# Third layer: the stream turned straight out of x_tok, and the order inside a slot written anew

## The chip, the cores and the metric

One Trainium2 chip, one core. The time is the device time of one launch in microseconds (us); less is better.

## The reference

Four cross-attention layers run one after the other on x (16 sequences of 64 tokens, width 256), in float32. The change lies in the fourth of them, which the kernel counts as number 3 (layers 0, 1, 2, 3) and which the change's description calls the third. Cut to what matters:

```python
# hidden_state: the stream after layer 2, 16 x 64 x 256; encoder_hidden_state: the context, the same shape
q = hidden_state @ Wq + bq                       # 32 heads of 8, in 8 groups of 4
k = encoder_hidden_state @ Wk + bk               # 8 heads of 8
v = encoder_hidden_state @ Wv + bv
scores = jnp.einsum('bkgld,bksd->bkgls', q, k) * scale + mask
attn = jax.nn.softmax(scores, axis=-1)
out = jnp.einsum('bkgls,bksd->bkgld', attn, v)   # back to 64 x 256
out = out @ Wo + bo
x = out + hidden_state
return layernorm(x) * gamma + beta
```

## The kernel before

Two sequences make one tile of 128 tokens, so there are 8 tiles. Two tiles, u = 0 and u = 1, are in flight at a time, so layer 3 takes TRIPS = 4 trips i = 0 to 3. A tile has four units of 128 x 512 probabilities; a trip has UNITS = 8 units, and two units make a half h (0 to 3). Halves 0 and 1 belong to tile u = 0, halves 2 and 3 to tile u = 1.

Each engine has a program of its own, written out by hand as slots k = 0 to 7 of a trip; the engines meet only at semaphores. An engine runs its list strictly in order, so an operation that waits holds up all that stands behind it. For one half the work goes through the engines like this:

- TensorE `scores3` (line 1391): 8 products into banks 0 to 3 of PSUM. There is one such buffer, so the next scores wait until VectorE has read both units (`s3_masked`).
- VectorE `half3`: `mask3` twice (line 1797), then `maxima3` (line 1804).
- GpSimd `less_max3` (line 1137), twice.
- ScalarE `exps3` (line 1636), twice.
- TensorE `turn3` (line 1402): four 128 x 128 transposes into bank 4, the only buffer. ScalarE `keep_turned3` (line 1642) copies it out, and the next turn waits for that copy.
- TensorE `values3` (lines 1419 and 1425): 16 + 8 small products for one half.

Once per tile there are, besides: `turn_stream3` (TensorE, line 1368: two transposes of the stream), `keep_stream3` (ScalarE, line 1623), `project_queries3` (TensorE, line 1375) and `keep_queries3` (ScalarE, line 1630), for the tile one trip ahead; `normalise3` (VectorE, lines 1816 and 1818: a reciprocal and a product, which gives attT), `out_project3` (TensorE, line 1439), `finish3` (VectorE, lines 1826 to 1832, the first of which writes `res`), and after that GpSimd `deviation3`, ScalarE `normalise_rows3` (line 1648), GpSimd `deliver3` and the store. Bank 7 is shared by the turned stream, the queries and the output projection; so `turn_stream3` waits, among others, for `q3_kept` of the other tile and, from trip 2's tiles on, for `res3_made` of the tile that used the bank before.

On TensorE the slots run ahead: slot k turns unit k + 2 and, when k is even, makes the scores of half k/2 + 3 (units past the trip's end belong to the next trip). VectorE's order per trip is: half3 in the even slots, `normalise3(i-1, 1)` in slot 1, `finish3(i-1, 1)` in slot 3, `normalise3(i, 0)` in slot 5, `finish3(i, 0)` in slot 7.

The stream lies in `x_tok`, one row of 256 per token and tile. TensorE does not read it there: SyncE's `load3` copies a tile by DMA into `x3_ring[:, u, :]`. The profile cuts digits from names, and shows x3_ring as x_ring, b_x3T as psum, q2 as q. `each_trip` writes trip 0 and trip 3 out, and runs trips 1 and 2 as one hardware loop.

Of the kernel before, what the change touches and what calls it, by code (L numbers as in the profile page):

```python
# [29 lines left out]
P = 128  # L30
B, S, H = 16, 64, 256
# [28 lines left out]
def each_trip(engine, body):  # L60


    body(0)
    with engine.Fori(1, TRIPS - 1) as i:
        body(i)
    body(TRIPS - 1)


def is_first(i):
    return isinstance(i, int) and i == 0  # L70


def is_last(i):
    return isinstance(i, int) and i == TRIPS - 1
# [22 lines left out]
def build(nc, a, out):  # L97
    ctx = ExitStack()
    with ctx:
# [3 lines left out]
        def sb(name, shape, dt=F32):  # L103
            return ctx.enter_context(nc.sbuf_tensor(name, shape, dt))
# [81 lines left out]
        ring = sb("ring", [P, SLOTS, KT, BT, 2, S])  # L186
        x_flat = sb("x_flat", [P, SLOTS, KT, BT, S])
        v2 = sb("v2", [P, SLOTS, BT, L2_HEADS // 2, 4, L2_D])
        x3_ring = sb("x3_ring", [P, SLOTS, H])
        k3z = sb("k3z", [P, SLOTS, BT, GROUPS, S])  # L190
        ring2_in = [nc.alloc_semaphore(name=f"ring2_in{u}") for u in range(SLOTS)]
        x3_in = [nc.alloc_semaphore(name=f"x3_in{u}") for u in range(SLOTS)]
        k3z_made = [nc.alloc_semaphore(name=f"k3z_made{u}") for u in range(SLOTS)]
        zero2 = nc.alloc_semaphore(name="zero2")

# [779 lines left out]
        with nc.Block() as block:  # L975
            @block.sync
            def _(sp):
                def trip(i):
                    for u in range(SLOTS if not is_first(i) else 0):
                        sp.wait_ge(v2_made[u], i)  # L980
                        sp.dma_start(ring[:, u, :, :, :, :], hT[:, SLOTS * i + u, :, :, :, :]).then_inc(ring2_in[u], 16)
                        sp.dma_start(x_flat[:, u, :, :, :], hT[:, SLOTS * i + u, :, :, 1, :]).then_inc(ring2_in[u], 16)

                each_trip(sp, trip)

                def load_values3(i, u):
                    if not is_first(i):
                        sp.wait_ge(o3_made[u], i)
                    sp.dma_start(v3z[:, u, :, :, :, :], v3[:, bass.ds(BT * (SLOTS * i + u), BT), :, :, :]).then_inc(v3z_in[u], 16)

                def load3(i, u):
                    if not is_first(i):
                        sp.wait_ge(x3T_made[u], i)
                    sp.dma_start(x3_ring[:, u, :], x_tok[:, SLOTS * i + u, :]).then_inc(x3_in[u], 16)

                def store3(i, u):
                    sp.wait_ge(result_made[u], i + 1)
                    sp.dma_start(out[SLOTS * i + u, :, :], result[:, u, :]).then_inc(stored[u], 16)

                for u in range(SLOTS):  # L1000
                    load_values3(0, u)
                for u in range(SLOTS):
                    sp.wait_ge(x3_kept[u], 1)
                    load3(0, u)

                def trip3(i):
                    if not is_last(i):
                        load3(i + 1, 0)
                        load3(i + 1, 1)
                    if not is_first(i):  # L1010
                        store3(i - 1, 0)
                    if not is_last(i):
                        load_values3(i + 1, 0)
                    if not is_first(i):
                        store3(i - 1, 1)
                    if not is_last(i):
                        load_values3(i + 1, 1)

                each_trip(sp, trip3)
                store3(TRIPS - 1, 0)  # L1020
                store3(TRIPS - 1, 1)
                for u in range(SLOTS):
                    sp.wait_ge(stored[u], 16 * TRIPS)
# [149 lines left out]
            def _(pe):  # L1173
# [183 lines left out]
                    last.then_inc(down_made[u], 1)  # L1357

                def turn_stream3(i, u):
                    pe.wait_ge(x3_in[u], 16 * (i + 1))  # L1360
                    if u or not is_first(i):
                        pe.wait_ge(q3_kept[1 - u], i + u)
                    else:
                        pe.wait_ge(yT_kept[1], TRIPS)
                    if not is_early(i):
                        pe.wait_ge(res3_made[u], i - 1)
                    for k in range(KT):
                        last = nc.tensor.transpose(b_x3T[:, k * P:(k + 1) * P], x3_ring[:, u, k * P:(k + 1) * P], ident[:, :])
                    last.then_inc(x3T_made[u], 1)

                def project_queries3(i, u):
# [33 lines left out]
                def values3(i, h):  # L1405
                    u, m = h // KT, h % KT
                    if m == 0:
                        pe.wait_ge(v3z_in[u], 16 * (i + 1))
                        if not is_first(i):
                            pe.wait_ge(att3_made[u], i)  # L1410
                        else:
                            pe.wait_ge((x3_kept[1], v2_kept[1])[u], TRIPS)
                    for p in range(2):
                        pe.wait_ge(p3T_kept[(2 * h + p) % UT], reached(i, 2 * h + p))

                    for b in range(BT):
                        for p in range(2):
                            for r in range(QUARTERS):
                                nc.tensor.matmul(
                                    b_o3[u][r * GROUPS * L3_D:(r + 1) * GROUPS * L3_D, m * P + b * S:m * P + (b + 1) * S],  # L1420
                                    v3z[:, u, b, r % 2, 2 * p:2 * p + 2, :], pT[:, 2 * h + p, r, b * S:(b + 1) * S],
                                    start=(p == 0), stop=(p == 1))
                    for p in range(2):
                        for r in range(QUARTERS):
                            last = nc.tensor.matmul(b_sum3[u][r * GROUPS * L3_D:(r + 1) * GROUPS * L3_D, m * P:(m + 1) * P],
                                                    ones3[:, p, :, :], pT[:, 2 * h + p, r, :], start=(p == 0), stop=(p == 1))
                    if m == KT - 1:
                        last.then_inc(o3_made[u], 1)
# [15 lines left out]
                def slot3(i, k):  # L1444
                    after = not is_last(i)
                    h = k // 2
                    if k % 2:
                        values3(i, h)
                    if k + 2 < UNITS:
                        turn3(i, k + 2)  # L1450
                    elif after:
                        turn3(i + 1, k + 2 - UNITS)
                    if k == 2 and not is_first(i):
                        out_project3(i - 1, 1)
                    if k == 6:
                        out_project3(i, 0)
                    if k % 2 == 0 and h + 3 < HALVES:
                        scores3(i, h + 3)
                    elif k % 2 == 0 and after:
                        scores3(i + 1, h + 3 - HALVES)  # L1460
                    if after and k == 0:
                        turn_stream3(i + 1, 0)
                    if after and k == 1:
                        project_queries3(i + 1, 0)
                    if after and k == 4:
                        turn_stream3(i + 1, 1)
                    if after and k == 5:
                        project_queries3(i + 1, 1)

                def trip3(i):  # L1470
                    if is_first(i):
# [24 lines left out]
                    down(i, 1)  # L1496

                each_trip(pe, mlp_trip)
                each_trip(pe, trip3)
                out_project3(TRIPS - 1, 1)  # L1500

            @block.scalar
            def _(act):
# [146 lines left out]

                def slot3(i, k):
                    after = not is_last(i)
                    if after and k == 1:
                        keep_stream3(i + 1, 0)
                    if after and k == 2:
                        keep_queries3(i + 1, 0)
                    if after and k == 5:
                        keep_stream3(i + 1, 1)
                    if after and k == 6:
                        keep_queries3(i + 1, 1)  # L1660
                    if k + 4 < UNITS:
                        exps3(i, k + 4)
                    elif after:
                        exps3(i + 1, k + 4 - UNITS)
                    if k + 2 < UNITS:
                        keep_turned3(i, k + 2)
                    elif after:
                        keep_turned3(i + 1, k + 2 - UNITS)
                    if k == 1 and not is_first(i):
                        normalise_rows3(i - 1, 0)  # L1670
                    if k == 5 and not is_first(i):
                        normalise_rows3(i - 1, 1)
# [256 lines left out]
```

## Time and profile before

| | |
|---|---|
| median of 3 runs | 361.64 us (360.63 to 361.91) |
| profiled execution | 361.46 us, of which the span is 359.6 us |
| granted TensorE clock, mean | 0.968 |
| busy share of the span | TensorE 87%, weight loads 71%, VectorE 56%, ScalarE 49%, GpSimd 33% |
| layer 3 alone | about 266 us to the end |

The span reaches from the first to the last instruction of the profiled execution; 1.9 us of its time lie around it. Busy shares are means over four layers with different limits, so what matters for this change is read from the stretch of layer 3.

### The profile page before, as it was taken

The page shows a single profiled execution, that of the slowest core. Times are in us where ns is not written, and L with a number is a line of the kernel's source. Part 1 is how long each engine was busy: PE and PEld are TensorE (multiplying, and loading weights), DVE is VectorE, ACT ScalarE, POOL GpSimd, SP SyncE. Part 2 cuts the span into 40 slices and gives each one's busy share as a digit, 9 for nine tenths or more (in the row PEclk, how much of TensorE's full clock was granted, in tenths as well). Part 3 has the DMA queues.
Part 4 walks back from the last instruction along what each step waited for, and adds up shares of the span by engine and source line. Part 5 has one row for each costly group of instructions (what it writes and reads, how often), then busy time and mean ns, then how long its engine had stood idle before and what let it go on. Part 6 is the DMA issues. An engine that isn't in the chain of part 4 may idle for free.

```text
span 359.6 us, 9912 instructions
## 1 busy us (share of the span) xinstructions
PE 312.5 (87%) x3824; PEld 255.3 (71%) x3824; DVE 201.6 (56%) x428; ACT 176.5 (49%) x458; POOL 119.0 (33%) x214
## 2 busy tenths in 40 slices
PE   8899988899968999999999699999977787677671
PEld 7788877799957687787877488888855555455350
DVE  4587886445550676686768530000056777668852
ACT  2556554245532676676667451320436645446431
POOL 4400131000003412444234321011037656667644
PEclk9999998999986999999999999999999999989996
DMA  3941186013400201110100000000000011100001
GB/s 88 283 188 41 31 265 144 0 45 75 132 16 1 76 16 47 46 46 31 44 0 3 2 2 31 0 0 0 16 15 2 16 46 34 59 15 15 31 16 44
DMA packets 23730, 17.63 MB, mean 49 GB/s; under 512 B 15056, under 2 KB 21472, under 8 KB 23696
## 3 DMA queue, kind: packets, MB, share of 16 engines
q1 hardware_dynamic: 22784, 13.64, 13.1%
q0 software_dynamic: 912, 3.52, 2.9%
q8 instruction: 23, 0.38, 0.4%
q14 instruction: 11, 0.09, 0.1%
HBM read 8.77 MB, written 1.05 MB: 27 GB/s over the span
## 4 chain that ended last, share of the span: by engine, by line
PE 46%; issue 7%; DVE 7%; POOL 5%; ACT 3%; POOLq 0%; DVEq 0%
PE psum L1355 8%; PE psum L1340 8%; PE psum L1227 5%; PE psum L1180 5%; PE psum L1244 4%; PE psum L1200 3%; PE psum L1218 3%; PE psum L1439 2%; PE psum L1259 2%; POOL sc L1137 2%; PE psum L1193 2%; DVE rsum L1816 2%; PE psum L1391 2%; DVE sc L1797 2%; PE psum L1402 2%
## 5 line engine op out<-in xcount | busy, mean ns | idle before, releaser
L1137 POOL TENSOR_TENSOR sc<-sc,nmax 128x512 f32<-128x512 f32 x32 | 32.7, 1042 | 23.2 <-DVE nmax L1804 23.2
L1715 DVE TENSOR_REDUCE nmax<-psum 128x8 f32<-128x1024 f32 x16 | 19.6, 1225 | 23.6 <-PE psum L1218 23.6
L1797 DVE TENSOR_TENSOR sc<-psum,ff_mask 128x512 f32<-128x512 f32 x32 | 20.6, 686 | 19.6 <-PE psum L1391 18.4
L1615 ACT ACTIVATE gT<-psum,columns 128x256 f32<-128x256 f32 x32 | 13.4, 470 | 33.4 <-PE psum L1340 33.4
L1402 PE MATMUL psum<-ident,sc 128*128 128x128 f32 x128 | 20.4, 282 | 10.8 <-ACT pT L1642 8.6
L1860 DVE TENSOR_TENSOR x_tok<-psum,x_tok 128x256 f32<-128x256 f32 (+1 forms) x8 | 3.4, 425 | 45.6 <-PE psum L1355 45.6
L1545 ACT COPY pT<-psum 128x512 f32<-128x512 f32 x32 | 18.7, 585 | 20.7 <-PE psum L1227 20.6
L1340 PE MATMUL psum<-yT,mlp_w 128*128 128x256 f32 (+1 forms) x128 | 28.6, 379 | 0.0
L1355 PE MATMUL psum<-mlp_w,gT 128*128 128x256 f32 x128 | 28.6, 380 | 0.0
L1642 ACT COPY pT<-psum 128x512 f32<-128x512 f32 x32 | 18.5, 578 | 19.4 <-PE psum L1402 19.3
L1355 PEld LDWEIGHTS psum<-mlp_w,gT 128*128 128x128 f32 x128 | 24.1, 190 | 3.5 <-issue 0.4
L1636 ACT ACTIVATE sc<-sc 128x512 f32<-128x512 f32 x32 | 20.2, 633 | 12.9 <-POOL sc L1137 12.9
L1340 PEld LDWEIGHTS psum<-yT,mlp_w 128*128 128x128 f32 x128 | 24.2, 190 | 3.2
L1402 PEld LDWEIGHTS psum<-ident,sc 128*128 128x128 f32 x128 | 13.4, 140 | 16.9 <-issue 13.0
L1032 POOL TENSOR_TENSOR kz<-keys,columns 128x512 f32<-128x512 f32 x16 | 16.3, 1042 | 21.4 <-DVE keys L1709 21.4
L1539 ACT ACTIVATE sc<-sc 128x512 f32<-128x512 f32 x32 | 20.2, 632 | 5.0 <-DVE sc L1724 4.4
L1724 DVE TENSOR_TENSOR sc<-psum,nmax 128x512 f32<-128x512 f32 x32 | 20.6, 686 | 0.9
L647 ACT ACTIVATE p<-psum,nmax 128x256 f32<-128x256 f32 x32 | 14.8, 469 | 12.8 <-DVE nmax L784 12.8
L1227 PE MATMUL psum<-ident,sc 128*128 128x128 f32 x128 | 20.8, 285 | 0.1
L1107 POOL TENSOR_TENSOR hT<-x_tok,rows_in 128x256 f32<-128x256 f32 (+1 forms) x8 | 5.1, 634 | 46.0 <-DVE x_tok L1860 46.0
L437 PE MATMUL psum<-mm,mn 128*128 128x256 f32 x64 | 18.4, 412 | 2.1 <-ACT mm L637 2.1
L1038 POOL COPY blank<-key_flags 128x128 int32<-128x128 int32 (+1 forms) x8 | 2.1, 290 | 54.0 <-POOLq L116 54.0
(173 smaller groups left out, 753.3 us busy)
## 6 DMA issues: line engine op xcount, KB each, us to landing
mlp_w<-in_mlp_w SPq DMA_DIRECT2D x2, 1024.0 KB, 8.5
ring<-hT SPq DMA_DIRECT2D x8, 256.0 KB, 2.4
squares<-in_squares POOLq DMA_DIRECT2D x1, 1536.0 KB, 11.3
x_ring<-in_x SPq DMA_DIRECT2D x8, 128.0 KB, 2.1
c_ring<-in_ctx SPq DMA_DIRECT2D x8, 128.0 KB, 2.1
l_weights<-in_l_weights POOLq DMA_DIRECT2D x1, 1024.0 KB, 5.9
c_ring<-hT SPq DMA_DIRECT2D x8, 128.0 KB, 2.3
x_ring<-hT SPq DMA_DIRECT2D x8, 128.0 KB, 2.3
```

The source lines that it names most:

```text
L1137: nc.gpsimd.tensor_tensor(s, s, spread(nmax[:, h, p * KVH:(p + 1) * KVH], 2, S), ALU.add)\
L1227: last = nc.tensor.transpose(b_p2T[:, r * P:(r + 1) * P], sc[:, k, r, :], ident[:, :])
L1340: last = nc.tensor.matmul(b_up[j][:, f * TOK:(f + 1) * TOK], mlp_w1[:, k, (2 * j + f) * P:(2 * j + f + 1) * P], yT[:, k, bass.ds(i * TOK, ...
L1355: last = nc.tensor.matmul(b_down[u][:, 0:H], gT[:, f, u * P:(u + 1) * P], mlp_w2[:, f, :], start=(f == 0), stop=(f == FT - 1))
L1402: last = nc.tensor.transpose(b_p3T[:, r * P:(r + 1) * P], sc[:, k, r, :], ident[:, :])
L1539: nc.scalar.activation(sc[:, k, :, :], sc[:, k, :, :], ACT.Exp).then_inc(p2_made[k % UT], 1)
L1545: nc.scalar.copy(pT[:, k, :, :], b_p2T.rearrange("p (r n) -> p r n", r=QUARTERS)).then_inc(p2T_kept[k % UT], 1)
L1636: nc.scalar.activation(sc[:, k, :, :], sc[:, k, :, :], ACT.Exp).then_inc(p3_made[k % UT], 1)
L1642: nc.scalar.copy(pT[:, k, :, :], b_p3T.rearrange("p (r n) -> p r n", r=QUARTERS)).then_inc(p3T_kept[k % UT], 1)
L1715: nc.vector.reduce_max(nmax[:, h, 0:KVH].rearrange("p (r o) -> p r o", o=2), b_s2.rearrange("p r (o n) -> p r o n", o=2), AX.X, negate=Tru ...
L1724: nc.vector.tensor_tensor(sc[:, k, :, :], b_s2[:, :, p * P:(p + 1) * P], spread(nmax[:, h, p:KVH:2], 2, P), ALU.add).then_inc(s2_less[k % ...
L1797: nc.vector.tensor_tensor(sc[:, k, :, :].rearrange("p r (g n) -> p r g n", g=2), b_s3[:, :, p * P:(p + 1) * P].rearrange("p r (g n) -> p r ...
```

## The change

`x3_ring`, its semaphores and the DMA copy are gone. `turn_stream3` reads `x_tok` itself; since that address depends on the trip, TensorE's four trips of layer 3 are all written out, and the hardware loop remains on the other engines. And the order inside TensorE's slots is new, as are ScalarE's two places for the stream and the queries. VectorE's and GpSimd's lists are unchanged.

```diff
-                def load3(i, u):
-                    if not is_first(i):
-                        sp.wait_ge(x3T_made[u], i)
-                    sp.dma_start(x3_ring[:, u, :], x_tok[:, SLOTS * i + u, :]).then_inc(x3_in[u], 16)
...
                 def trip3(i):
-                    if not is_last(i):
-                        load3(i + 1, 0)
-                        load3(i + 1, 1)
...
                 def turn_stream3(i, u):
-                    pe.wait_ge(x3_in[u], 16 * (i + 1))
+                    pe.wait_ge(x3_kept[u], 1 if is_first(i) else TRIPS)
                     if u or not is_first(i):
                         pe.wait_ge(q3_kept[1 - u], i + u)
...
                     for k in range(KT):
-                        last = nc.tensor.transpose(b_x3T[:, k * P:(k + 1) * P], x3_ring[:, u, k * P:(k + 1) * P], ident[:, :])
+                        last = nc.tensor.transpose(b_x3T[:, k * P:(k + 1) * P], x_tok[:, SLOTS * i + u, k * P:(k + 1) * P], ident[:, :])
...
                 def slot3(i, k):
                     after = not is_last(i)
                     h = k // 2
-                    if k % 2:
-                        values3(i, h)
+                    if after and k == 0:
+                        turn_stream3(i + 1, 0)
+                    if after and k == 4:
+                        turn_stream3(i + 1, 1)
                     if k + 2 < UNITS:
                         turn3(i, k + 2)
                     elif after:
                         turn3(i + 1, k + 2 - UNITS)
+                    if k % 2:
+                        values3(i, h)
+                    elif h + 3 < HALVES:
+                        scores3(i, h + 3)
+                    elif after:
+                        scores3(i + 1, h + 3 - HALVES)
+                    if after and k == 0:
+                        project_queries3(i + 1, 0)
+                    if after and k == 4:
+                        project_queries3(i + 1, 1)
                     if k == 2 and not is_first(i):
                         out_project3(i - 1, 1)
                     if k == 6:
                         out_project3(i, 0)
-                    if k % 2 == 0 and h + 3 < HALVES:
-                        scores3(i, h + 3)
-                    elif k % 2 == 0 and after:
-                        scores3(i + 1, h + 3 - HALVES)
-                    if after and k == 0:
-                        turn_stream3(i + 1, 0)
-                    if after and k == 1:
-                        project_queries3(i + 1, 0)
-                    if after and k == 4:
-                        turn_stream3(i + 1, 1)
-                    if after and k == 5:
-                        project_queries3(i + 1, 1)
...
-                each_trip(pe, trip3)
+                for i in range(TRIPS):
+                    trip3(i)
...
@@ ScalarE @@
                 def slot3(i, k):
                     after = not is_last(i)
+                    if after and k == 0:
+                        keep_stream3(i + 1, 0)
                     if after and k == 1:
-                        keep_stream3(i + 1, 0)
-                    if after and k == 2:
                         keep_queries3(i + 1, 0)
+                    if after and k == 4:
+                        keep_stream3(i + 1, 1)
                     if after and k == 5:
-                        keep_stream3(i + 1, 1)
-                    if after and k == 6:
                         keep_queries3(i + 1, 1)
```

How this reads in the program. TensorE before, inside the loop (trips 1 and 2), from the output projection of slot 2 to the one of slot 6; 1391 is the scores, 1402 a turn, 1419 and 1425 the values of a half, 1368 the stream, 1375 the queries' projection, 1439 the output projection:

```order
L1439 MATMUL psum<-squares,attT 128x256 x2
L1384 REGISTER_ALU
L1391 MATMUL psum<-k3z,q2 64x256 x8
L1419 MATMUL psum<-pT,v3z 32x64 x16
L1425 MATMUL psum<-pT,ones3 32x128 x8
L1402 MATMUL psum<-ident,sc 128x128 x8
L1384 REGISTER_ALU
L1391 MATMUL psum<-k3z,q2 64x256 x8
L1368 MATMUL psum<-ident,x3_ring 128x128 x2
L1419 MATMUL psum<-pT,v3z 32x64 x16
L1425 MATMUL psum<-pT,ones3 32x128 x8
L1402 MATMUL psum<-ident,sc 128x128 x4
```

TensorE in the changed kernel, from the output projection of slot 2 to the scores of slot 6; the lines have moved by 14: 1377 is the scores, 1388 a turn, 1405 and 1411 the values, 1354 the stream, 1361 the queries' projection, 1425 the output projection:

```order
L1425 MATMUL psum<-squares,attT 128x256 x2
L1388 MATMUL psum<-ident,sc 128x128 x4
L1405 MATMUL psum<-pT,v3z 32x64 x16
L1411 MATMUL psum<-pT,ones3 32x128 x8
L1354 MATMUL psum<-ident,x_tok 128x128 x2
L1388 MATMUL psum<-ident,sc 128x128 x4
L1377 MATMUL psum<-k3z,q2 64x256 x8
L1361 MATMUL psum<-x3T,squares 128x128 x4
L1388 MATMUL psum<-ident,sc 128x128 x4
L1405 MATMUL psum<-pT,v3z 32x64 x16
L1411 MATMUL psum<-pT,ones3 32x128 x8
```

What moved: the scores stood behind the output projection and now stand ahead of it; two turns stood back to back (the x8 row) behind the values, and now a turn stands on each side of them; the stream stood behind the scores of slots 0 and 4, and now opens those slots.

## Rows read from the trace of the kernel before

**Rows 1.** Busy times in a trip: us, then each engine's busy us (x instructions).

```profile
291.56:311.00 19.44, 15.36 (x312) 10.76 (x312) 14.47 (x24) 10.84 (x23) 14.98 (x24) 1.00 0.10 34
```

**Rows 2.** Waits, 272 to 351 us: engine, line, released by, total us, times, longest.

```profile
PE psum L1402 <- ACT pT L1642: 8.6, 12, 1.0
...
PE psum L1439 <- DVE attT L1818: 7.5, 5, 1.8
...
PE psum L1368 <- DMA x_ring<-x_tok: 0.8, 2, 0.5
```

**Rows 3.** Timeline, half a trip: start, us, engine, line, operation, [idle before, releaser].

```profile
297.37 0.42 DVE L1818 TENSOR_TENSOR attT<-psum,rsum 128x256 f32<-128x256 f32 x1
...
297.85 1.13 PE L1439 MATMUL psum<-squares,attT 128*128 128x256 f32 x4 [1.33 <-DVE attT L1818]
...
298.91 0.69 PE L1391 MATMUL psum<-k3z,q 32*64 32x256 f32 x16
...
299.53 0.65 PE L1419 MATMUL psum<-pT,v3z 128*32 128x64 f32 x32
...
299.92 1.29 DVE L1797 TENSOR_TENSOR sc<-psum,ff_mask 128x512 f32<-128x512 f32 x2 [2.12 <-PE psum L1391]
...
300.55 0.66 PE L1402 MATMUL psum<-ident,sc 128*128 128x128 f32 x4
...
301.25 0.59 ACT L1642 COPY pT<-psum 128x512 f32<-128x512 f32 x1 [2.16 <-PE psum L1402]
...
301.98 0.63 PE L1402 MATMUL psum<-ident,sc 128*128 128x128 f32 x4 [0.77 <-ACT pT L1642]
...
302.38 0.41 DVE L1826 TENSOR_TENSOR res<-psum,hT 128x256 f32<-128x256 f32 x1
...
302.54 0.69 PE L1391 MATMUL psum<-k3z,q 32*64 32x256 f32 x16
...
303.15 0.44 PE L1368 MATMUL psum<-ident,x_ring 128*128 128x128 f32 x2
...
303.39 1.27 DVE L1797 TENSOR_TENSOR sc<-psum,ff_mask 128x512 f32<-128x512 f32 x2
...
303.52 0.65 PE L1419 MATMUL psum<-pT,v3z 128*32 128x64 f32 x32
...
304.70 1.22 DVE L1804 TENSOR_REDUCE nmax<-sc 128x16 f32<-128x1024 f32 x1
...
305.33 1.06 PE L1375 MATMUL psum<-x3T,squares 128*128 128x128 f32 x8
...
305.83 1.75 DVE L1816 RECIPROCAL rsum<-psum 128x256 f32<-128x256 f32 x1
...
306.26 0.63 PE L1402 MATMUL psum<-ident,sc 128*128 128x128 f32 x4
...
307.61 0.42 DVE L1818 TENSOR_TENSOR attT<-psum,rsum 128x256 f32<-128x256 f32 x1
...
308.34 1.10 PE L1439 MATMUL psum<-squares,attT 128*128 128x256 f32 x4 [1.45 <-ACT q L1630]
```

**Rows 4.** Timeline, TensorE's output projections of the other half trips.

```profile
287.44 1.13 PE L1439 MATMUL psum<-squares,attT 128*128 128x256 f32 x4 [1.38 <-DVE attT L1818]
...
319.47 1.94 PE L1439 MATMUL psum<-squares,attT 128*128 128x256 f32 x4 [1.82 <-DVE attT L1818]
...
331.23 1.13 PE L1439 MATMUL psum<-squares,attT 128*128 128x256 f32 x4 [1.45 <-DVE attT L1818]
...
341.65 1.13 PE L1439 MATMUL psum<-squares,attT 128*128 128x256 f32 x4 [1.49 <-DVE attT L1818]
```

**Rows 5.** Busy times, 320 to 324 us, in the columns of rows 1 (the granted clock is 0.62).

```profile
320.00:324.00 4.00, 4.00 (x71) 2.31 (x69) 1.19 (x2) 0.08 (x1) 0.64 (x2) 0.62 0.09 33
```

**Rows 6.** Timeline, TensorE's two turns on either side of the loop's branch back.

```profile
311.01 0.66 PE L1402 MATMUL psum<-ident,sc 128*128 128x128 f32 x4
...
312.43 0.63 PE L1402 MATMUL psum<-ident,sc 128*128 128x128 f32 x4 [0.77 <-ACT pT L1642]
```

More of the change, by code:

```diff
@@ L188, in build @@
         v2 = sb("v2", [P, SLOTS, BT, L2_HEADS // 2, 4, L2_D])
-        x3_ring = sb("x3_ring", [P, SLOTS, H])
         k3z = sb("k3z", [P, SLOTS, BT, GROUPS, S])
         ring2_in = [nc.alloc_semaphore(name=f"ring2_in{u}") for u in range(SLOTS)]
-        x3_in = [nc.alloc_semaphore(name=f"x3_in{u}") for u in range(SLOTS)]
         k3z_made = [nc.alloc_semaphore(name=f"k3z_made{u}") for u in range(SLOTS)]
@@ L1001, in _ @@
                     load_values3(0, u)
-                for u in range(SLOTS):
-                    sp.wait_ge(x3_kept[u], 1)
-                    load3(0, u)
                 def trip3(i):
-                    if not is_last(i):
-                        load3(i + 1, 0)
-                        load3(i + 1, 1)
                     if not is_first(i):
```

## The prediction, made before the changed kernel ran

> **What bounds the kernel now.** The page comes first: TensorE has the greatest busy share, but that is a mean over four layers, and only the last is touched. So the second view is the busy time of one trip of that layer, trip 1 [rows 1]: in 19.44 us TensorE works 15.36, GpSimd 14.98, VectorE 14.47, ScalarE 10.84. Nobody is full. A layer in which three engines are at three quarters is bound by a loop of waits among them, and the table of waits says which: TensorE's turns wait 8.6 us for ScalarE's copy out of bank 4, and its output projections 7.5 us for VectorE's attT; the DMA into x3_ring costs TensorE only 0.8 us over two waits [rows 2]. The removed ring alone is therefore worth at most 0.8 us.
>
> The third view is the timeline of half a trip, one tile's share of the work [rows 3]. I call the scores of slots 2 and 6 B, and those of slots 0 and 4 A. From one output projection at 297.85 to the next at 308.34 the chain that closes is: output projection 1.06 (to 298.91), scores B 0.62 (to 299.53), values 1.02 (to 300.55), a turn and ScalarE's copy of it 0.70 + 0.73 (to 301.98), the second turn 0.56 (to 302.54, where scores A start), until VectorE masks A 0.85 (303.39), two masks 1.31 (304.70), the maximum 1.13 (305.83), the reciprocal 1.78 (307.61), attT and the step to TensorE 0.73 (308.34). The sum is 10.49. Half of it TensorE waits for VectorE, and half of it VectorE waits for TensorE: its mask of B at 299.92 comes after 2.12 us of idleness, because B is queued behind the output projection, which itself waits for attT, though B needs nothing from it. That false order is what the trace shows to be dear.
>
> **The change, part by part.** *Scores ahead of the output projection.* B no longer stands behind the wait for attT. Let 0 be the start of VectorE's attT. TensorE: output projection at 0.48 (297.37 to 297.85), turn at 1.54, values at 2.10, free at 3.12. VectorE does not wait for B now: mask B at 0.45, maximum at 1.76, `res` at 2.89 (the steps 1.31 and 1.13 as above), and `res` takes 0.41, so 3.30. Two strands that stood in a row now run side by side.
>
> *The stream opens the slot.* Before, it stood behind scores A and cost the loop nothing; now its 0.37 (303.15 to 303.52) is ahead of them, and so is its wait for `res3_made`. Counting every instruction of the step: two transposes, no DMA. It may start at 3.36 (3.30 and 0.06 for the semaphore, an estimate), which is 0.24 after TensorE is free. Behind it: a turn 0.56, so scores A start at 4.29. What is queued behind the waiting stream is thus exactly the turn and A, and VectorE waits for A.
>
> *The turns parted by values and scores.* Before, a pair of turns met the copy between them: 0.70 + 0.73 for 0.56 of work, 0.87 lost in the loop per half trip. Now a half's values (1.02) or the scores stand between two turns, and these cover most of the 1.43. If that cover fails (ScalarE late with a copy), 0.4 to 0.9 comes back at that turn.
>
> *From A to the next attT.* Mask A begins 1.01 after scores A when VectorE is idle (298.91 to 299.92), and 0.85 was seen at 302.54; I take 1.01, as VectorE will be idle. Then 1.31, 1.13 and 1.78: mask A 5.30, maximum 6.61, reciprocal 7.74, attT 9.52. The new period is 9.52 us against 10.49. With 0.85 it would be 9.36; with 0.3 more on the stream's wait, 9.82.
>
> *The queries close the slot.* The projection (0.93, from 305.33 to 306.26) follows scores A. From A to B there are scores 0.61, projection 0.93, turn 0.56, values 1.02, turn 0.56, together 3.68: B starts at 7.97 and can be masked at 8.98, and VectorE wants it at 9.97. The slack is 1.0 us; within it the projection, 0.93, costs nothing. Without that cover it costs 0.93 a half trip. ScalarE's x3T copy is wanted 1.54 after the stream starts; its moved steps are the same work in another slot, and ScalarE is idle for 44% of the trip [rows 1]: nothing. TensorE's own work in a period, with both scores, is about 7.9 us, so it does not become the bound.
>
> *The loop written out.* On TensorE the turn after the branch back comes 1.42 us after the one before it (311.01 to 312.43, [rows 6]), and the like pair inside a trip takes 1.43 (300.55 to 301.98, [rows 3]). So the branch costs TensorE nothing here, and I count nothing; the bound on the other side is the 0.77 of idleness in front of that turn. The Trainium skill says otherwise in "Runtime: NRT & Kernel Launch", section "Instruction fetch mechanics": a taken branch breaks the sequential fetch and stalls the engine, and unrolling avoids it, whereas straight code streams in hidden. By that rule the sum would gain a stall more; the row of TensorE does not agree with it.
>
> *SyncE.* Two DMA issues a trip and their waits go from its queue; loads of v3z and the stores were never waited for by a computing engine in [rows 2], so nothing.
>
> **The sum.** From the first output projection at 287.44 to the one at 341.65 are five half trips, 54.21 us [rows 4]. Two of them are long: 308.34 to 319.47 took 11.13, and 319.47 to 331.23 took 11.76, in which the granted clock fell (0.62 over 320 to 324, [rows 5]), to TensorE's lower level of 1.2 GHz in part, after TensorE had been idle for 1.82 us. In the changed kernel four are full, 4 x 9.52 = 38.1, and the fifth has neither stream nor projection: turn at 3.12, A at 3.68, mask 4.69, maximum 6.00, reciprocal 7.13, attT 8.91. Together 47.0, a gain of 7.2. Of this 1.3 (11.76 less 10.49) is the clock and 0.6 (11.13 less 10.49) a hitch whose like should fall into VectorE's new idle time before mask A. Ahead of 287.44 the slots fill, and behind 341.65 the last slots end on the same reciprocals and projections: nothing for either. The stream's wait and TensorE meet within 0.24 us of each other, and where two strands are that near I choose to add 0.1 a period, 0.5. So the gain is 6.7: 361.46 - 6.7 = 354.8 us. The profiled execution is within 0.2 of the median 361.64, so the forecast stands for the median too.
>
> **The rivals.** *The low clock comes all the same.* In the last trip TensorE waits some 2 us before its output projection (period 8.91, own work about 6, two waits), longer than the 1.82 after which the clock fell before; in the full periods it waits about 1.4, as before 297.85 (1.33) where it did not fall. Price 1.3: 356.1 us. *Little of it arrives.* The false order is gone, but the stream's new wait for `res` and ScalarE's copies give it back, and only the DMA wait falls: 361.46 - 0.8 = 360.7. Against it: `res` was written at 302.38, between B's maximum and A's mask, so no later than VectorE's own list allows. *Slower.* One mechanism: scores B late behind the projection. B has 1.0 us of slack; each us beyond lengthens every period. Before's mean is 54.21 / 5 = 10.84, so B must be 2.3 us later than worked out to lose all, 2.7 to be slower by a measurable amount. Two turns between A and B that wait 1.0 each (the longest in [rows 2]) and a projection that waits about 0.9 for ScalarE behind an exponential give 2.9: period 11.4, and 361.46 + 2.9 = 364.3 us. For it: all three depend on ScalarE's order, and the copies now stand behind `keep_stream3`, which waits for the stream. Against it: ScalarE is the least busy. *The branch rule.* If writing out the loop does save a stall, at most the 0.77 above: 354.0.
>
> **How the numbers follow.** The forecast's own case has 0.58 (353.6 to 356.0), the clock 0.21 (to 357.5), little 0.09, slower 0.09, the branch rule 0.03. Within 0.5%, 1.8 us, a measurement of this kernel can't tell a change. Faster: 0.58 + 0.21 + 0.03 = 0.82; same 0.09; slower 0.09. The range reaches from 353.0 (mask A at 0.85, and no added 0.5) up to 358.5, halfway to the case of little gain.
>
> **What would show it.** In the timeline after: output projections about 9.5 us apart, the last pair 8.9; the scores of slots 2 and 6 ahead of them by about 1.5 us and no idle time on VectorE between attT and the mask of B; about 1 us of it before the mask of A; the stream's transposes released by VectorE's `res`, by 0.2 to 0.3; "turn waits for ScalarE's copy" cut from 8.6 to under 4 us. I am wrong if the mask of B still waits for TensorE, if ScalarE releases the projection, or if the periods are over 10 us.

## The result and the profile after

The changed kernel takes 352.71 us (median of 4 runs, 351.86 to 353.42); the kernel before, timed beside it, 361.77. The ratio is 0.974, 95% interval 0.9701 to 0.9779: 2.6% faster, 9.1 us. The forecast was 354.8, the range 353.0 to 358.5: the sign and the mechanism came as forecast, the size lies 0.3 us outside the range. The profiled execution took 352.03 us with a span of 350.2. A ratio leaves out a run that took over 1.5% more than the fastest of its kernel; among all the runs below that is one, of scores_first (363.44 us).

First TensorE's waits in layer 3, 266 to 343 us, in the columns of [rows 2]:

```profile
PE psum L1425 <- DVE attT L1805: 7.5, 7, 2.3
PE psum L1388 <- ACT pT L1629: 5.8, 10, 1.0
...
PE psum L1354 <- DVE res L1813: 1.1, 4, 0.3
```

The turns' waits for ScalarE fell from 8.6 to 5.8 us, the DMA's are gone, and a new one is there, the stream's for `res`, 1.1 us in four. The output projection still waits 7.5 us for attT, but the scores no longer stand behind it. The timeline shows that, half a trip in the form of [rows 3] (1425 output projection, 1388 turn, 1354 stream, 1377 scores; VectorE 1784 mask, 1805 attT, 1813 res):

```profile
294.98 0.42 DVE L1805 TENSOR_TENSOR attT<-psum,rsum 128x256 f32<-128x256 f32 x1
...
295.32 1.28 DVE L1784 TENSOR_TENSOR sc<-psum,ff_mask 128x512 f32<-128x512 f32 x2
...
295.46 1.13 PE L1425 MATMUL psum<-squares,attT 128*128 128x256 f32 x4 [0.91 <-DVE attT L1805]
...
297.77 0.41 DVE L1813 TENSOR_TENSOR res<-psum,hT 128x256 f32<-128x256 f32 x1
...
298.33 0.41 PE L1354 MATMUL psum<-ident,x_tok 128*128 128x128 f32 x2 [0.29 <-DVE res L1813]
...
298.58 0.60 PE L1388 MATMUL psum<-ident,sc 128*128 128x128 f32 x4
...
299.11 0.69 PE L1377 MATMUL psum<-k3z,q 32*64 32x256 f32 x16
...
299.90 1.29 DVE L1784 TENSOR_TENSOR sc<-psum,ff_mask 128x512 f32<-128x512 f32 x2 [1.04 <-PE psum L1377]
...
303.24 0.69 PE L1377 MATMUL psum<-k3z,q 32*64 32x256 f32 x16
...
304.14 0.42 DVE L1805 TENSOR_TENSOR attT<-psum,rsum 128x256 f32<-128x256 f32 x1
...
304.62 1.13 PE L1425 MATMUL psum<-squares,attT 128*128 128x256 f32 x4 [0.69 <-DVE attT L1805]
```

The scores of slot 6 (the second half's) start at 303.24, 1.38 us ahead of the projection; the mask of the second half follows attT at once (294.98, 295.32), where it came after 2.12 us of idleness before. VectorE is now idle once a period, 1.04 us, ahead of the first half's mask. The stretch from 294.98 to 304.14 is 9.16 us.

Busy times of one period, in the columns of [rows 1]: TensorE 7.84 in 9.16 us, VectorE 7.94, with the clock at 1.00.

```profile
295.46:304.62 9.16, 7.84 (x158) 5.68 (x158) 7.94 (x13) 5.75 (x14) 7.54 (x13) 1.00 0.10 31
```

Output projections start at 286.07, 295.46, 304.62, 314.02, 323.19 and 331.81; the first and the last of them:

```profile
286.07 1.13 PE L1425 MATMUL psum<-squares,attT 128*128 128x256 f32 x4 [0.29 <-DVE attT L1805]
...
331.81 1.13 PE L1425 MATMUL psum<-squares,attT 128*128 128x256 f32 x4 [1.59 <-DVE attT L1805]
```

So five half trips take 45.74 us instead of 54.21, 8.47 less. The spans differ by 9.4 (359.6 less 350.2): 8.47 here, 1.37 because the first of them starts earlier (287.44 to 286.07), and 0.4 back behind the last (17.95 us before, 18.39 after, where the last output projection ran at 1.59 us instead of 1.13 on a low clock). Of the 1.37, 1.02 was there before layer 3 began: the first turned stream starts at 255.23 before and at 254.21 after, though nothing ahead of it computes anything else.

### The profile page after: what moved, and what is told of

Read it like the earlier page. It is cut to its first block, busy times and chain, and to the rows that moved or that the text cites. A ratio compares the mean times of both kernels' runs of the same rounds, so it can differ in the third digit from the quotient of the medians.

```text
span 350.2 us, 9883 instructions
## 1 busy us (share of the span) xinstructions
PE 308.4 (88%) x3824; PEld 253.0 (72%) x3824; DVE 201.3 (57%) x428; ACT 176.4 (50%) x458; POOL 119.2 (34%) x214
## 4 chain that ended last, share of the span: by engine, by line
PE 47%; DVE 10%; issue 6%; POOL 3%; ACT 3%; POOLq 0%; DVEq 0%
PE psum L1341 8%; PE psum L1326 8%; PE psum L1213 5%; PE psum L1166 5%; PE psum L1230 4%; DVE rsum L1803 3%; PE psum L1186 3%; DVE sc L1784 3%; PE psum L1204 3%; PE psum L1245 2%; PE psum L1179 2%; PE psum L1388 2%; PE psum L1377 2%; PE psum L1425 1%; POOL sc L1123 1%
## 5 line engine op out<-in xcount | busy, mean ns | idle before, releaser
L1388 PEld LDWEIGHTS psum<-ident,sc 128*128 128x128 f32 x128 | 14.3, 140 | 13.0 <-issue 8.9
L1166 PE MATMUL psum<-ring,squares 128*128 128x256 f32 x64 | 17.1, 416 | 3.1 <-PEq L116 2.7
```

Source lines behind the costliest of these rows:

```text
L1166: last = nc.tensor.matmul(b_kv2[:, m * H:(m + 1) * H], l2_kw[:, k, m * P:(m + 1) * P], ring[:, u, k, :, :, :], start=(k == 0), stop=(k == ...
L1388: last = nc.tensor.transpose(b_p3T[:, r * P:(r + 1) * P], sc[:, k, r, :], ident[:, :])
```

## The experiments

My theory going in (theory 1) was the prediction's: the order carries the gain, ring and loop nothing. Its rival (theory 2): the missing DMA and branch carry a good part. Theory 3: the 1.0 us ahead of layer 3 is chance.

All periods below are the five half trips between the first and the sixth output projection of the profile, in us. The second column is the kernel's median, the third that of the runs of before that were timed beside it. The latter moves from 360.83 to 363.04, so a difference between two rows of the second column is uncertain by 1 to 2 us; the periods are not.

| kernel | median, us | before beside it | ratio to before (95%) | periods | sum |
|---|---|---|---|---|---|
| before | 361.77 |  |  | 10.41, 10.49, 11.13, 11.76, 10.42 | 54.21 |
| ring_gone | 361.71 | 361.44 | 0.9964 to 1.0023 | 10.41, 10.50, 11.13, 11.75, 10.43 | 54.22 |
| order_only | 362.24 | 361.44 | 0.9994 to 1.0045 | 12.38, 9.71, 14.42, 9.70, 8.63 | 54.84 |
| scores_first | 358.56 | 361.44 | 0.9879 to 0.9959 | 9.80, 9.58, 10.72, 9.58, 9.58 | 49.26 |
| changed | 352.71 | 361.77 | 0.9701 to 0.9779 | 9.39, 9.16, 9.40, 9.17, 8.62 | 45.74 |
| out_first | 364.53 | 363.04 | 1.0025 to 1.0069 | 11.39, 11.37, 11.51, 12.46, 10.42 | 57.15 |
| values_first | 357.54 | 363.04 | 0.9815 to 0.9887 | 9.80, 9.58, 9.81, 9.58, 9.57 | 48.34 |
| stream_later | 356.46 | 363.04 | 0.9784 to 0.9867 | 9.19, 9.40, 9.47, 9.24, 8.74 | 46.04 |
| out_later | 357.69 | 363.04 | 0.9811 to 0.9888 | 10.05, 10.13, 10.18, 10.13, 10.38 | 50.87 |
| ring_early | 352.37 | 361.76 | 0.9701 to 0.9780 | 9.39, 9.16, 9.41, 9.16, 8.63 | 45.75 |
| dve_unrolled | 352.40 | 361.76 | 0.9705 to 0.9766 | 9.16, 9.17, 9.16, 9.17, 8.62 | 45.28 |
| stream_early | 351.19 | 361.76 | 0.9685 to 0.9751 | 8.82, 9.03, 8.84, 8.61, 8.62 | 43.92 |
| stream_early_dve | 351.72 | 360.83 | 0.9703 to 0.9776 | 8.82, 8.82, 8.82, 8.59, 8.62 | 43.67 |

### The two halves of the change alone

**ring_gone**: the ring goes, the order stays.

```diff
-                        last = nc.tensor.transpose(b_x3T[:, k * P:(k + 1) * P], x3_ring[:, u, k * P:(k + 1) * P], ident[:, :])
+                        last = nc.tensor.transpose(b_x3T[:, k * P:(k + 1) * P], x_tok[:, SLOTS * i + u, k * P:(k + 1) * P], ident[:, :])
...
-                each_trip(pe, trip3)
+                for i in range(TRIPS):
+                    trip3(i)
```

> The stream is read from x_tok, the ring and its DMA are gone and TensorE's layer-3 loop is written out, but every engine keeps the order of before. Theory 1 (the order is all that counts): 0 to 0.8 us faster than before, 361 us, output projections still about 10.5 us apart. Theory 2 (the missing DMA and the missing branch carry a good part of the 9 us): at least 3 us faster. Theory 3 (about 1 us of the gain fell before layer 3 and is chance): the first turned stream starts anywhere from 254.2 to 255.2 us.

361.71 us, and the periods are those of before to 0.01. Neither the DMA nor TensorE's loop was worth anything in that order; theory 2 falls in its simple form. Its first turned stream starts at 253.96, with unchanged work ahead of it, as theory 3 has it.

**order_only**: the order comes on TensorE and ScalarE, ring and loop stay.

```diff
                 def slot3(i, k):
                     after = not is_last(i)
                     h = k // 2
+                    if after and k == 0:
+                        turn_stream3(i + 1, 0)
+                    if after and k == 4:
+                        turn_stream3(i + 1, 1)
...
                 each_trip(pe, trip3)
```

> The ring, its DMA and TensorE's loop stay as before; only TensorE's and ScalarE's order in the slots is that of the changed kernel. Theory 1: within 1 us of the changed kernel, 352.5 to 353.7. Theory 2: 356 us or more.

362.24 us: no gain. My theory 1 falls here in the form in which I had it. TensorE's and SyncE's rows of order_only at the first slot 0 of the loop:

```profile
289.06 0.48 SPq L989 DMA_DIRECT2D v3z<-v  x1
...
289.85 1.13 SPq L994 DMA_DIRECT2D x_ring<-x_tok  x2
...
292.06 0.41 PE L1368 MATMUL psum<-ident,x_ring 128*128 128x128 f32 x2 [3.06 <-DMA x_ring<-x_tok]
```

The stream at the slot's head waits 3.06 us for its DMA, whose issue at 289.85 stands in SyncE's list behind the v3z load of 289.06, which waits for the values of slot 7, the step just ahead of the stream on TensorE. It comes twice, in the periods of 12.38 and 14.42 (3.93 us the second time, with a granted clock of 0.50 from 316 to 320 us behind it); the others are short. In the order of before the scores ran in between and hid that latency but for the 0.8 us of [rows 2]. So theory 4: the order carries the gain, but it uses up the cover of the ring's load; the direct read is what makes that free.

**ring_early** keeps ring and order, and moves the load.

```diff
+                    if i < TRIPS - 1:
+                        load_values3(i + 1, 0)
+                    if i + 2 < TRIPS:
+                        load3(i + 2, 0)
+                        load3(i + 2, 1)
```

> The changed kernel's order with the DMA ring kept, but each load of the ring issued half a trip or more ahead: SyncE's list is written out, the load stands ahead of the store and the v3z load that it was queued behind. Theory 4 (the ring cost nothing by itself; it was the load's place in SyncE's queue that met the stream at the slot's head): the 3 us DMA waits are gone, 352.5 to 354.5 us. Rival (the DMA's 2 us latency itself is on the chain): over 358 us.

352.37 us, the changed kernel's time and its periods to 0.01, with a ring and TensorE's loop. So the place of the load in SyncE's queue cost order_only its gain, not the copy and not TensorE's branch. SyncE's loop is written out in this version too, which no run parts from the move of the load; but in order_only the issue at 289.06 ends after 0.48 us and the next starts at 289.85, so at most 0.3 of the 3.06 us is left for SyncE's loop.

### The order, edit by edit

**scores_first**, one edit in the kernel before:

```diff
+                    if k % 2 == 0 and h + 3 < HALVES:
+                        scores3(i, h + 3)
+                    elif k % 2 == 0 and after:
+                        scores3(i + 1, h + 3 - HALVES)
                     if k == 2 and not is_first(i):
                         out_project3(i - 1, 1)
```

> The kernel before, with one edit: the scores stand ahead of the output projection in slots 2 and 6. Theory 1: the scores leave the chain (0.62 a half trip) and the mask's wait behind them is covered, the two turns back to back stay in it: periods of 9.7 to 9.9 us instead of 10.5, 4 us faster, and up to 6 if the low clock goes too: 356 to 358 us. The rival, that parting the turns is the main thing: less than 2 us faster.

358.56 us (358.32 without the run at 363.44), 2.9 less than the 361.44 of before beside it; the periods are 4.95 less in sum, of which some 1.3 is the low clock of [rows 5], absent here. The greatest single part of the gain, as theory 1 says; the end-to-end figure is just above what I expected, and this profile also took 33.94 us from the first turned stream to the first projection, with a clock of 0.59 from 270 to 278 us. Its long period, 10.72, holds a wait of 1.54 us for the ring's DMA at 313.29: the earlier scores use up that cover here already.

**out_first**, the same edit undone in the changed kernel:

```diff
+                    if k == 2 and not is_first(i):
+                        out_project3(i - 1, 1)
+                    if k == 6:
+                        out_project3(i, 0)
                     if k % 2:
                         values3(i, h)
...
-                    if k == 2 and not is_first(i):
-                        out_project3(i - 1, 1)
-                    if k == 6:
-                        out_project3(i, 0)
```

> The changed kernel with the output projection of slots 2 and 6 put back ahead of the scores. Theory 1: VectorE's mask of the second half waits again until the projection and the scores are through, about 2.1 us a period later, and the stream's wait for res moves with it: periods of 11.3 us, 361 to 364 us. A rival, that the order of turns and values carries the gain: under 357 us.

364.53 us, 0.25 to 0.69% more than before beside it: in the new order the false wait costs 11.4 us in five periods, since the stream's wait for `res` moves with it (1.52 us at 291.49). About 1 of the 11.4 is a low clock, 0.66 from 320 to 324 us, in the period of 12.46.

**values_first**, the odd slots' values ahead of the turn again:

```diff
+                    if k % 2:
+                        values3(i, h)
                     if k + 2 < UNITS:
                         turn3(i, k + 2)
```

> The changed kernel with the values back ahead of the turn in the odd slots, so that two turns stand back to back across the slot boundary but for the stream. Theory 1: turn, copy, turn takes 1.43 where the stream and the first turn leave 0.25 of cover; the scores of slots 0 and 4 come about 0.4 us later, in each of 4 to 5 periods: 1.5 to 2.5 us slower than the changed kernel, about 354.7. If the copy is covered anyway: the same.

357.54 us. The periods are 2.6 longer in sum, 0.4 to 0.95 each, as the two turns back to back predict; the rest of the 4.8 between the medians is behind the last period, where the clock fell to 0.57 from 336 to 340 us, and ahead of layer 3 (first turned stream at 255.25). The 2.6 is just above the 1.5 to 2.5 that I expected; the rest can't be put down to the edit.

**stream_later**, the stream behind the scores:

```diff
                     if k % 2:
                         values3(i, h)
...
+                    if after and k == 0:
+                        turn_stream3(i + 1, 0)
+                    if after and k == 4:
+                        turn_stream3(i + 1, 1)
+                    if after and k == 1:
                         project_queries3(i + 1, 0)
...
+                    if after and k == 5:
                         project_queries3(i + 1, 1)
```

> The changed kernel with the stream's two transposes behind the scores of slots 0 and 4, and the queries' projection behind the values of slots 1 and 5. Theory 1: the stream (0.25) and its wait for res (0.28) leave the chain: periods of 8.7 to 8.8 us instead of 9.3, 2 us faster than the changed kernel, about 350.7. If the later queries hold up the scores of slots 2 and 6: the same or slower.

356.46 us, 3.7 more than the changed kernel, against what I expected. In this kernel's timeline the second half's scores now wait for the queries:

```profile
308.44 0.69 PE L1377 MATMUL psum<-k3z,q 32*64 32x256 f32 x16 [0.28 <-ACT q L1617]
```

They start 5.68 us after the first half's (302.76), where the changed kernel has 4.13 (299.11 to 303.24); attT is at 307.80, so the mask is late. The periods are no shorter (46.04), and filling the slots takes longer: 36.42 us from the first turned stream to the first projection instead of 31.86. How much of that is the order is open, for the clock was low there as well, 0.74, 0.50 and 0.91 in the three stretches of 4 us from 272 us on.

**out_later**, the output projection behind the values of slots 3 and 7:

```diff
-                    if k == 2 and not is_first(i):
+                    if k == 3 and not is_first(i):
                         out_project3(i - 1, 1)
-                    if k == 6:
+                    if k == 7:
                         out_project3(i, 0)
```

> The changed kernel with the output projection behind the turn and the values of slots 3 and 7. Theory 1: nothing, within 0.5 us, because the stream at the head of the next slot waits for res, and res waits for VectorE's own list (the second half's masks and maximum), not for the projection. If TensorE's work between attT and the scores is what closes the loop: 3 us or more faster.

357.69 us, 5.0 slower; expected was nothing. Its timeline:

```profile
307.69 0.63 PE L1388 MATMUL psum<-ident,sc 128*128 128x128 f32 x4 [0.92 <-ACT pT L1629]
...
309.27 1.13 PE L1425 MATMUL psum<-squares,attT 128*128 128x256 f32 x4
...
310.55 0.42 DVE L1813 TENSOR_TENSOR res<-psum,hT 128x256 f32<-128x256 f32 x1 [0.69 <-PE psum L1425]
```

The projection was the cover of ScalarE's late copy: without it the turn of slot 3 waits 0.92 us, the projection starts 2.28 us after attT (306.99) instead of 0.48, and `res` waits for it. I had counted the loop through VectorE's list alone.

### The size

**dve_unrolled**:

```diff
-                each_trip(dve, trip3)
+                for i in range(TRIPS):
+                    trip3(i)
```

> The changed kernel with VectorE's loop over the trips of layer 3 written out too. Theory: the periods that hold slot 0 are 0.23 us longer than the others (mask of A 1.02 us after its scores, not 0.79) because VectorE comes from its loop's branch or reads an address out of a register; written out, all four are 9.16 and the time falls by 0.5 us. Rival: the 0.23 is ScalarE's or TensorE's, and nothing changes.

All four full periods are 9.16 or 9.17: the 0.23 us is VectorE's loop. (The branch or the address read from a register: no run parts them.) The time, 352.40, can't be told from 352.71. In the changed kernel the mask of slot 0 in the loop starts 1.02 us after its scores (289.72 to 290.74), that of slot 4 0.79 (299.11 to 299.90).

The same loop very likely makes the 0.6 us "hitch" of before's period of 11.13, though before was not run with VectorE's loop written out. VectorE's list goes back from trip 1 to trip 2 ahead of this mask:

```profile
314.75 1.29 DVE L1797 TENSOR_TENSOR sc<-psum,ff_mask 128x512 f32<-128x512 f32 x2 [0.92 <-issue]
```

It starts 1.76 us after its scores (312.99), not 0.85, and VectorE was idle for 0.92 us ahead of it without waiting for anything that the profile shows. The row is the same in all three profiles of before and in ring_gone. In the changed kernel VectorE waits for TensorE at that place anyway (1.27 us, to 309.30), so the hitch is gone, as the prediction expected.

**before_again, before_third, after_again, after_third, after_fourth** are the two kernels themselves, profiled again.

> The kernel before once more, for a second profile. If the 1.3 us of low clock at 319 us and the 1.0 us that the changed kernel is ahead at its first turned stream belong to the kernels, this one shows both again: first turned stream at 255.2 us, a period of 11.8 us. If they are chance, they move.

> The kernel before, a third profile. If the place of the low clock ahead of layer 3 belongs to the kernel, the mean granted clock from 100 to 118 us is 0.72 again and the first turned stream at 255.2 to 255.3; if it is chance, 0.81 and 253.7 to 254.7 turn up too.

> The changed kernel once more, for a second profile. If the periods of 9.39, 9.16, 9.40, 9.17 and 8.62 us belong to the order, they come again within 0.05; the first turned stream may lie anywhere from 253.7 to 255.4 us, with the granted clock around 100 to 118 us.

> The changed kernel, a third profile. Kernel's own: 0.81 and 253.7 to 254.2 again. Chance: 0.72 and 255.2 turn up.

> The changed kernel, a fourth profile, for the same question: 0.81 if it is the kernel's own, 0.72 now and then if it is chance. The five periods come to 45.7 us in either case.

| profile | us | clock 100 to 118 us | first turned stream | to first projection | five periods |
|---|---|---|---|---|---|
| before | 361.46 | 0.72 | 255.23 | 32.21 | 54.21 |
| before_again | 361.40 | 0.72 | 255.28 | 32.19 | 54.21 |
| before_third | 360.80 | 0.81 | 254.71 | 32.20 | 54.18 |
| changed | 352.03 | 0.81 | 254.21 | 31.86 | 45.74 |
| after_again | 351.95 | 0.81 | 253.67 | 32.69 | 45.74 |
| after_third | 351.66 | 0.81 | 253.50 | 32.68 | 45.72 |
| after_fourth | 355.20 | 0.72 | 257.59 | 31.87 | 45.73 |

The periods repeat to 0.03 us. The way to layer 3 does not: one and the same kernel comes there between 253.50 and 257.59. Busy times in the columns of [rows 1], of after_fourth, where the granted clock from 50 to 64 us is 0.76:

```profile
50.00:64.00 14.00, 11.48 (x61) 9.86 (x61) 9.92 (x21) 4.93 (x19) 4.67 (x6) 0.76 0.81 211
```

And of after_third, where it is 1.00 there, and 0.82 later, from 270 to 278 us:

```profile
50.00:64.00 14.00, 11.23 (x83) 9.93 (x81) 11.54 (x26) 5.92 (x22) 4.67 (x6) 1.00 0.75 201
```

Theory 3 holds: the 1.02 us is chance. In all 18 profiles of this case, edited kernels too, the first turned stream follows the granted clocks of two stretches, 50 to 64 and 100 to 118 us: 253.50 to 253.96 where they are 1.00 and 0.81, 254.05 to 254.71 with 0.88 and 0.81, 255.23 to 255.41 with 0.88 and 0.72, 257.59 with 0.76 and 0.72. The 0.8 in "to first projection" is a low clock from 270 to 278 us, in two of the four; over the 18 it stands in just the nine profiles that reach the first turned stream by 254.05. So an early arrival there loses part of its lead again. What is not chance is the low clock of [rows 5]: all three profiles of before have it between 316 and 324 us (mean 0.79 each), none of the four of the changed kernel.

### A faster version

**stream_early** puts the stream into the gap ahead of the output projection; the wait for `res` moves to the queries' projection, ScalarE copies the stream between its exponential and its copy of the turn.

```diff
                     if after and k == 0:
                         project_queries3(i + 1, 0)
...
+                    if after and k == 2:
+                        turn_stream3(i + 1, 1)
+                    if k == 6 and i + 2 < TRIPS:
+                        turn_stream3(i + 2, 0)
                     if k == 2 and not is_first(i):
                         out_project3(i - 1, 1)
```

> The changed kernel with the stream's transposes half a trip earlier, between the scores of slots 2 and 6 and the output projection, where TensorE is idle for 0.7 to 0.9 us; the wait for res moves to the queries' projection, the output projection waits for ScalarE's copy of the stream instead. ScalarE's loop is written out for it. Theory 1: stream 0.25 and its wait 0.28 leave the chain, up to 0.1 comes back at the output projection: periods of 8.75 us, 1.5 to 2.3 us faster than the changed kernel, about 351. Rival: the copy comes late behind an exponential that waits for GpSimd, and the output projection loses as much: no faster.

```profile
294.94 0.44 PE L1352 MATMUL psum<-ident,x_tok 128*128 128x128 f32 x2
...
295.93 1.12 PE L1425 MATMUL psum<-squares,attT 128*128 128x256 f32 x4 [0.55 <-DVE attT L1810]
```

The stream runs at 294.94 in what was idle time, and the projection still starts 0.49 us after attT (295.44). 351.19 us, ratio 0.9718; the periods are 43.92 in sum, 1.8 less than the changed kernel's. ScalarE's loop is written out in it too, and no run parts that from the move. The profile had the low clock at 270 us too.

**stream_early_dve** adds VectorE's written-out loop (the edit of dve_unrolled).

> The kernel with the stream's transposes ahead of the output projection, and VectorE's loop written out as well. If the 0.2 us of the loop's masks is on its chain too, the period of 9.03 us falls to 8.8 and the time by 0.2 to 0.5 us, to about 350.8; else it stays at 351.2.

The period of 9.03 fell to 8.82, so VectorE's loop is on this chain too. The time, 351.72, doesn't show it, nor do the intervals part either version from the changed kernel end to end: shown is 1.8 to 2.1 us of the chain in the profile, not a faster median.

## Why the prediction was right in sign and short in size

*What bounds the layer: right.* The loop of waits with its false order was there; scores_first alone takes 4.95 us out of it, and out_first puts 11.4 back (some 1.3 and 1 of these are the low clock).

*Scores, output projection, stream's wait: right.* The projection 0.48 after attT, the stream 3.35 after it (3.36 worked out), released by `res` after 0.29. That the two figures agree to 0.01 is luck: `res` started at 2.79, not 2.89, and the step from its end to the stream took 0.15, not 0.06.

*The period: the step that failed.* I worked out 9.52 and 8.91 for the last, and chose to add 0.1 to each; they are 9.16 to 9.40 and 8.62. Two terms were mis-sized. "Its 0.37" and "a turn 0.56" for stream and turn measured 0.25 and 0.53, 0.15 together in four periods, 0.6: 0.37 is the step from the stream to the *values* in [rows 3], and in the new order a turn follows it. And "I take 1.01" for the mask came from a row inside VectorE's loop; the mask of the trip ahead of the loop, in the same trace, starts 0.79 after its scores (288.50):

```profile
289.29 1.29 DVE L1797 TENSOR_TENSOR sc<-psum,ff_mask 128x512 f32<-128x512 f32 x2 [1.91 <-PE psum L1391]
```

In the changed kernel it measured 0.79 or 0.80 in three of five periods, 0.7 together, and the 1.02 of the other two is the loop's (dve_unrolled). With the allowance of 0.5, which nothing justified, that is the 1.8 between the 6.7 forecast for the five periods and the 8.47 measured. Outside the periods I counted nothing; there filling the slots gained 0.35 and the end lost 0.4, which happen to cancel.

*The low clock: right.* It is gone together with the long wait, 1.3 us, and the rival that it stays did not come, the last trip's wait being 1.59, not 2. But the length of that one wait does not decide it: TensorE waited 1.49 ahead of the projection at 341.65 in before and at 342.12 in ring_gone, and only in ring_gone did the clock fall (0.72 from 340 to 344 us); in out_first it fell behind a wait of 1.54, shorter than the 1.59. The cause stays open.

*The ring and SyncE's queue: right in the number, wrong in the reason.* "The removed ring alone is worth at most 0.8": ring_gone, nothing. But I took it for idle baggage. With the ring where it stood, the new order gains nothing (order_only).

*The loop written out: right.* It is worth nothing on TensorE, in ring_gone and ring_early alike, so the case of the branch rule fell. A stall shorter than what TensorE waits there anyway, 0.77 us before and 0.28 in ring_early, would not show. The Trainium skill's rule of "Runtime: NRT & Kernel Launch", section "Instruction fetch mechanics", is narrower than the prediction put it: it gives the stall to a taken branch whose target lies outside the window of instructions that the engine holds. No stall shows on TensorE, and whether the loop's start lay in that window, no run here shows. What a loop cost was found on VectorE: 0.23 us at one mask, by dve_unrolled, and 0.9 at the mask at 314.75 in before.

*Turns and copies: partly.* "Under 4 us" of waits for ScalarE were 5.8, and from the first half's scores to the second's it took 4.13, not 3.68; that lies within the slack of 1.0. In the chain these waits do not stand, as out_later shows by what happens when they do.

*The slower rival.* It did not come in the changed kernel, but its mechanism is real: stream_later makes the second half's scores 1.55 us later than the changed kernel does, and its periods lose by that what the stream's place saved (46.04 for 45.74).

*The range.* Its lower end, "mask A at 0.85, and no added 0.5", works out to 353.4, not 353.0. With the periods as measured the sum would have been 361.46 - 8.47 = 353.0, at the very edge. That left nothing for the way to layer 3, which moves by 1 us and more from run to run: the changed kernel's own runs go from 351.66 to 355.20.

## What to carry to other kernels

Look in an in-order queue for an operation that waits for something which the operation behind it does not need, and price the swap by walking the loop of waits once round, both strands; the walk was within 4% here. Take each step's duration from a row with the same neighbour and the same kind of loop. And before an operation is moved to the head of a slot, ask for its DMA what it is queued behind: the same order gave 9 us or nothing, by where one load stood in SyncE's list.

## What the runs showed of the hardware

A DMA of 128 KB from x_tok into the ring, issued from 289.85, held TensorE until 292.06. VectorE's first mask in a hardware loop started 0.23 us later after its scores than the same one written out, and where VectorE had nothing to wait for, 0.92 us of idle time stood at the loop's way back. The granted clock fell at places that change from run to run (around 50 to 64, 100 to 118 and 270 to 278 us) and one and the same kernel came to layer 3 between 253.50 and 257.59 us by them, while the fall at 319 us came in all three profiles of before, behind 1.8 us of idle TensorE, and in none of the four of the changed kernel. In ring_gone and out_first it fell behind waits of 1.49 and 1.54 us as well.
